# The ninth one-hot look-up of a recommendation tower moved ahead of the grams and widened to all four tiles

**Profiler page.** How to read it: one execution, slowest core, us unless ns; L and a number is a source line. 1 busy time by engine, 2 the same in 40 slices (tenths; PEclk the granted TensorE clock), 3 DMA queues, 4 the chain that set the end, 5 groups by cost and what they waited for, 6 DMA issues and landing times.

```text
span 116.7 us, 3696 instructions
## 1 busy us (share of the span) xinstructions
PE 101.2 (87%) x1533; PEld 81.7 (70%) x1533; DVE 83.8 (72%) x220; ACT 79.1 (68%) x155; POOL 70.7 (61%) x78
## 2 busy tenths in 40 slices
PE   5999999699898979969749999989997796896992
PEld 5999876466585747656648977867766685695981
DVE  2089999999999999876599595970659504768141
ACT  3199799999999999996693776840568303792130
POOL 2367777776777678777777777777777760000000
PEclk9999999999999999999999999999999999999999
DMA  2999999999999651992211222122222110000000
GB/s 37 287 273 300 266 251 238 218 245 242 220 295 376 239 140 45 263 313 59 63 46 45 60 55 53 45 51 66 55 51 66 46 45 22 6 6 8 0 0 1
DMA packets 6766, 14.87 MB, mean 127 GB/s; under 512 B 1943, under 2 KB 2584, under 8 KB 6749
## 3 DMA queue, kind: packets, MB, share of 16 engines
q1 hardware_dynamic: 4354, 9.53, 31.0%
q0 software_dynamic: 2240, 4.59, 15.5%
q10 hardware_dynamic: 154, 0.51, 1.3%
HBM read 14.62 MB, written 0.00 MB: 125 GB/s over the span
## 4 chain that ended last, share of the span: by engine, by line
PE 39%; ACT 31%; issue 11%; DVE 10%; POOL 4%; DMA 2%; DVEq 0%; POOLq 0%; ACTq 0%
ACT feat L412 9%; DVE z L440 9%; PE gram_ps L679 7%; ACT distance L563 6%; ACT table_hi L555 5%; PE h_ps L749 4%; PE h_ps L708 4%; ACT one_hot L566 4%; PE h_ps L747 4%; PE h_ps L709 3%; PE h_ps L712 3%; POOL rows_sb L383 3%; ACT z_hi L599 2%; ACT w_hi L571 2%; DMA rows_sb<-tbl,ids_sb 2%
## 5 line engine op out<-in xcount | busy, mean ns | idle before, releaser
L383 POOL DMA_INDIRECT rows_sb<-tbl,ids_sb x70 | 69.9, 998 | 24.5 <-issue 20.1
L477 DVE TENSOR_SCALAR_CACHE_REDUCE one_hot<-ids_spread_sb,row_number 125x512 fp32r<-125x512 int32 (+1 forms) x50 | 33.4, 729 | 4.4 <-DMA ids_spread_sb<-ids_by_table 4.4
L660 PE MATMUL fill_ps<-one_hot,table_hi 125*128 125x512 f32 (+1 forms) x72 | 21.1, 409 | 3.4 <-DVE one_hot L477 3.4
L440 DVE COPY z<-gram_ps 27x112 f32<-27x112 f32 x64 | 16.8, 262 | 5.8 <-PE gram_ps L679 5.0
L440 ACT COPY z<-gram_ps 27x112 f32<-27x112 f32 x64 | 15.4, 241 | 7.4 <-PE gram_ps L679 6.7
L412 ACT COPY feat<-fill_ps 128x512 f32<-128x512 f32 (+2 forms) x24 | 18.9, 841 | 2.2 <-PE fill_ps L642 1.4
L660 PEld LDWEIGHTS fill_ps<-one_hot,table_hi 125*128 125x128 f32 x72 | 12.0, 188 | 9.3 <-DVE one_hot L477 7.8
L664 PE MATMUL fill_ps<-one_hot,table_lo 125*128 125x512 f32 (+1 forms) x72 | 17.1, 379 | 0.0
L679 PEld LDWEIGHTS gram_ps<-feat 128*27 128x27 f32 x1024 | 10.8, 104 | 6.9 <-issue 5.4
L679 PE MATMUL gram_ps<-feat 128*27 128x27 f32 x1024 | 13.0, 193 | 2.6 <-ACT feat L412 1.6
L664 PEld LDWEIGHTS fill_ps<-one_hot,table_lo 125*128 125x128 f32 x72 | 13.0, 188 | 2.8 <-DVE table_lo L487 0.2
(11 more groups left out here) (65 smaller groups left out, 126.9 us busy)
## 6 DMA issues: line engine op xcount, KB each, us to landing
raw_sb<-tbl SPq DMA_DIRECT2D x7, 448.0 KB
ids_spread_sb<-ids_by_table SPq DMA_DIRECT2D x9, 256.0 KB, 8.5
rows_sb<-tbl,ids_sb POOLq DMA_INDIRECT x70, 5.6
raw_sb<-w SPq DMA_DIRECT2D x2, 512.0 KB, 5.4
h<-w SPq DMA_DIRECT2D x1, 512.0 KB, 7.5
w_sb<-w SPq DMA_DIRECT2D x1, 512.0 KB
raw_sb<-tbl ACTq DMA_DIRECT2D x1, 448.0 KB
h<-tbl SPq DMA_DIRECT2D x1, 448.0 KB
```

Source lines behind the costliest of these rows:

```text
L383: pool.indirect_dma_start(rows_sb[:, t % 2, i, :], None, tables[f], bass.IndirectOffsetOnAxis(ap=ids_sb[:, t, f:f + 1], axis=0),).then_inc ...
L440: last = copy_on(engine)(dst, src.rearrange("f s g -> f g s"))
L477: nc.vector.tensor_scalar(chunk, ids_looked_up(n), this_row, 0.0, ALU.is_equal, ALU.add, accum_out=hits[0:SPREAD, n, c:c + 1]).then_inc(on ...
L660: nc.tensor.matmul(into, table_hi[0:SPREAD, m % 2, c], one_hot_chunk(m, c), start=(c == 0), stop=False)
```

**Timings so far.**

| what | value |
|---|---|
| median of 3 runs | 118.68 us |
| the profiled execution, its own time | 118.58 us |
| its span | 116.7 us |
| TensorE busy | 101.2 us (87%) |
| VectorE busy | 83.8 us (72%) |
| ScalarE busy | 79.1 us (68%) |
| GpSimd busy, 70 gathers | 69.9 us, mean 998 ns |
| VectorE, TensorE, ScalarE in 20 to 30 us | 10.00, 8.36, 9.84 us of 10 |
| the same in 60 to 70 us | 8.53, 9.91, 6.46 us of 10 |
| cast z_hi<-z, x8 | mean 566 ns |
| granted TensorE clock | 0.998 |

**Computes.**

```python
# 512 samples; 26 embedding tables of 128 columns, with 1000 to 125000 rows
e = stack([tbl_f[ids[:, f]] for f in range(26)], axis=1)
all_emb = concatenate([bottom[:, None, :], e], axis=1)        # 512 x 27 x 128
gram = einsum('bfd,bgd->bfg', all_emb, all_emb)
z = gram[:, TRIU_I, TRIU_J]                                   # 351 pairs
h = concatenate([z, bottom], axis=1)                          # 512 x 479
h = maximum(h @ W_top1 + b_top1, 0)                           # 479 x 512
h = maximum(h @ W_top2 + b_top2, 0)                           # 512 x 256
y = h @ W_top3                                                # 256 x 1
```

**Modification.** The ninth table is looked up for all four tiles (`LATE_FROM = 0`), as the ninth of the look-ups ahead of the first gram, and no longer gathered; its load stands ahead of the loads of W1. One more group of gathered rows stands between the look-ups. The eighth table has two chunks by ScalarE, as the first seven. On ScalarE's queue the load of table 0 is issued behind the small product that makes `minus_row`. For the last tile the turn and the bias of tile 2 stand ahead of its first gram, layer two of tile 2 ahead of its second, and the last cast to `z_hi` is cut in two (3 and 4 of 7 chunks), with layer one waiting for the first part alone before its first three chunks.

```diff
--- before.py
+++ after.py
@@ -46,7 +46,7 @@
 FIRST_GATHERED = 1 + len(ONE_HOT)
 
 LATE_TABLE = GATHERED[-1]
-LATE_FROM = 2
+LATE_FROM = 0
 LATE_SAMPLES = BATCH // TILES * (TILES - LATE_FROM)
 LOOKED_UP = ONE_HOT + [LATE_TABLE]
 LATE = len(ONE_HOT)
@@ -60,13 +60,15 @@
 ROUNDS = 2
 Z_CHUNKS = -(-FEATURES // CLASSES)
 
+Z_FIRST = 3
+
 W1_PIECE = 2
 W1_PIECES = -(-Z_CHUNKS // W1_PIECE)
 HALF = P // 2
 
-TWO_BY_SCALAR = (0, 1, 2, 3, 4, 5, 6)
+TWO_BY_SCALAR = (0, 1, 2, 3, 4, 5, 6, 7)
 LOW_PART_AT = 4
-ALTERNATE = (7, 8)
+ALTERNATE = (8,)
 RAW_BUFFERS = 5
 IDS_BUFFERS = 4
 WARM_UP = 24
@@ -81,21 +83,23 @@
 def order_of_work():
 
     g = [[("group", t, k) for k in range(len(GROUPS))] for t in range(TILES)]
-    look_ups = [("one_hot", n) for n in range(len(ONE_HOT))]
+    look_ups = [("one_hot", n) for n in range(len(LOOKED_UP))]
     layer1, turn, layer2, bias, bottom = ([(kind, t) for t in range(TILES)] for kind in STAGES)
     gram = [[("gram", t, r) for r in range(ROUNDS)] for t in range(TILES)]
     last_turns = [("turn", LAST, half) for half in range(2)]
 
-    late = ("one_hot", LATE)
     items = [look_ups[0], ("bottom",)]
-    between = g[0] + g[1][:2]
+    between = g[0] + g[1][:3]
     for n, look_up in enumerate(look_ups[1:]):
         items += [look_up] + between[n:n + 1]
 
 
-    items += [gram[0][0], bottom[0], gram[0][1]] + g[1][2:] + [layer1[0], late]
+    items += [gram[0][0], bottom[0], gram[0][1]] + g[1][3:] + [layer1[0]]
     for t in range(1, TILES):
-        items += [gram[t][0], turn[t - 1], bias[t - 1], bottom[t], gram[t][1], layer2[t - 1]]
+        if t == LAST:
+            items += [turn[t - 1], bias[t - 1], gram[t][0], bottom[t], layer2[t - 1], gram[t][1]]
+        else:
+            items += [gram[t][0], turn[t - 1], bias[t - 1], bottom[t], gram[t][1], layer2[t - 1]]
         if t == 1:
             items += g[2] + [layer1[1]]
         elif t == 2:
@@ -106,8 +110,7 @@
 
 def order_of_loads():
 
-    return ([("table", n) for n in range(len(ONE_HOT))] + [("w1", i) for i in range(W1_PIECES)] +
-            [("table", LATE)])
+    return [("table", n) for n in range(len(LOOKED_UP))] + [("w1", i) for i in range(W1_PIECES)]
 
 
 STAGES = ("layer1", "turn", "layer2", "bias", "bottom_product")
@@ -117,7 +120,7 @@
 TURNS = [w for w in WORK if w[0] == "turn"]
 BEFORE_GRAM = sum(w in FILLS for w in WORK[:WORK.index(("gram", 0, 0))])
 
-W1_AFTER = [FILLS.index(("one_hot", len(ONE_HOT) - n)) for n in (3, 2, 2, 1)]
+W1_AFTER = [FILLS.index(("one_hot", len(LOOKED_UP) - n)) for n in (3, 2, 2, 1)]
 
 
 def emptied_by(n):
@@ -257,6 +260,7 @@
         gram_done = sem("gram_done")
         z_ready = [sem("z_ready_vector"), sem("z_ready_scalar")]
         z_hi_ready = sem("z_hi_ready")
+        z_hi_first_ready = sem("z_hi_first_ready")
         z_lo_ready = sem("z_lo_ready")
         layer1_done = sem("layer1_done")
         h1_ready = [sem("h1_ready_vector"), sem("h1_ready_scalar")]
@@ -295,22 +299,18 @@
 
             return ids_spread_sb[:, n % IDS_BUFFERS]
 
-        def late(tensor):
-
-            return tensor.rearrange("p (b t) -> p b t", t=TILES)[:, :, LATE_FROM:]
-
         def samples_looked_up(n):
-            return LATE_SAMPLES if n == LATE else BATCH
+            return BATCH
 
         def ids_looked_up(n):
-            return late(ids_bc(n)[0:SPREAD]) if n == LATE else ids_bc(n)[0:SPREAD]
+            return ids_bc(n)[0:SPREAD]
 
         def one_hot_chunk(n, c):
             return one_hot[0:SPREAD, n % 2, c, 0:samples_looked_up(n)]
 
         def like_ids(tensor, n):
 
-            return tensor.rearrange("p (b t) -> p b t", t=TILES - LATE_FROM) if n == LATE else tensor
+            return tensor
 
         def load_table(queue, n):
 
@@ -399,8 +399,7 @@
             elif item[0] == "one_hot":
                 src, dst = bank[:], feat[:, :, 1 + item[1]]
                 if item[1] == LATE:
-                    src = bank[:, 0:LATE_SAMPLES].rearrange("d (b t) -> d b t", t=TILES - LATE_FROM)
-                    dst = late(feat[:, :, FEATURES - 1])
+                    dst = feat[:, :, FEATURES - 1]
             elif item[0] == "turn":
                 empty_turn(engine, item, bank)
                 return
@@ -500,7 +499,7 @@
                     n = FILLS.index(item)
                     if emptied_by(n) == 0:
                         empty_fill(dve, 0, n)
-                    if item[0] == "one_hot" and item[1] + 2 < len(ONE_HOT):
+                    if item[0] == "one_hot" and item[1] + 2 < len(LOOKED_UP):
                         make_one_hot(item[1] + 2)
                     for i in range(W1_PIECES):
                         if W1_AFTER[i] == n:
@@ -517,8 +516,6 @@
                         nc.vector.tensor_tensor(round_of(z_lo[:, t % 2], r), z[:, :, :, r],
                                                 round_of(z_hi[:, t % 2].bitcast(F32), r),
                                                 ALU.subtract).then_inc(z_lo_ready, 1)
-                    if t == 0:
-                        make_one_hot(LATE)
                 elif item[0] == "layer1":
                     t = item[1]
                     for part, (bank, columns) in enumerate(layer1_parts(t)):
@@ -570,9 +567,9 @@
                 act.wait_ge(w1_loaded[i], 16)
                 nc.scalar.copy(w1_part(w1_hi, i), raw("w1", i)).then_inc(w1_hi_ready, 1)
 
-            load_table(act, 0)
             act.wait_ge(row_number_ready, 1)
             nc.scalar.mul(minus_row[:], row_number[:], -1.0).then_inc(minus_row_ready, 1)
+            load_table(act, 0)
             act.wait_ge(minus_row_ready, 1)
             act.wait_ge(one_ready, 1)
             split_table(0)
@@ -596,9 +593,12 @@
                     act.wait_ge(z_ready[1], ROUNDS * t + r + 1)
                     if t >= 2:
                         act.wait_ge(layer1_done, t - 1)
-                    nc.scalar.copy(round_of(z_hi[:, t % 2], r), z[:, :, :, r]).then_inc(z_hi_ready, 1)
-                    if t == 0 and r == ROUNDS - 1:
-                        split_table(LATE)
+                    if (t, r) == (LAST, ROUNDS - 1):
+                        nc.scalar.copy(round_of(z_hi[:, t % 2], r)[:, 0:Z_FIRST], z[:, 0:Z_FIRST, :, r]).then_inc(z_hi_first_ready, 1)
+                        nc.scalar.copy(round_of(z_hi[:, t % 2], r)[:, Z_FIRST:Z_CHUNKS],
+                                       z[:, Z_FIRST:Z_CHUNKS, :, r]).then_inc(z_hi_ready, 1)
+                    else:
+                        nc.scalar.copy(round_of(z_hi[:, t % 2], r), z[:, :, :, r]).then_inc(z_hi_ready, 1)
                 elif item[0] == "layer1":
                     t = item[1]
                     for part, (bank, columns) in enumerate(layer1_parts(t)):
@@ -703,8 +703,14 @@
                     pe.wait_ge(w1_lo_ready, W1_PIECES)
                 for bank, columns in layer1_parts(t):
                     into = bank[:, columns]
-                    pe.wait_ge(z_hi_ready, ROUNDS * (t + 1))
+                    if t == LAST:
+                        pe.wait_ge(z_hi_ready, ROUNDS * t + 1)
+                        pe.wait_ge(z_hi_first_ready, 1)
+                    else:
+                        pe.wait_ge(z_hi_ready, ROUNDS * (t + 1))
                     for g in range(Z_CHUNKS):
+                        if t == LAST and g == Z_FIRST:
+                            pe.wait_ge(z_hi_ready, ROUNDS * (t + 1))
                         nc.tensor.matmul(into, z_hi[:, t % 2, g], w1_hi[:, g, columns], start=False, stop=False)
                         nc.tensor.matmul(into, z_hi[:, t % 2, g], w1_lo[:, g, columns], start=False, stop=False)
                     pe.wait_ge(z_lo_ready, ROUNDS * (t + 1))
```

**Outcome.** The edit cost 7.8% of the run time.

| | before | after |
|---|---|---|
| median of 5 runs | 119.13 us | 130.41 us |
| ratio, 95% interval | | 1.078 (1.068 to 1.087) |
| the profiled execution, its own time | 118.58 us | 130.41 us |
| its span | 116.7 us | 128.6 us |
| granted TensorE clock, mean | 0.998 | 0.947 |

The forecast was slower, 121.7 us with a range to 123.2. The direction held; the size was about three times what was forecast (9.2 us by the ratio, against 3.0). The ratio uses the faster executions alone, of the changed kernel those that took 127.3 to 128.8 us; the profiled one took 130.41, so that its span grew by more than 9.2 us. All seven executions of the changed kernel lost clock (mean granted clock 0.934 to 0.986); where the falls lie is seen in the profiled one alone.

What follows compares the result with a forecast made beforehand. The prediction took VectorE and ScalarE as full in the front stage, with the middle sliding: 5.4 - 1.8 + 0.4 - 0.6 - 0.3 = +3.1 us, giving 121.7 us, range 119.8 to 123.2.

Steps and rivals of the forecast that it cites:

- Step 1: Front stage, VectorE and ScalarE full: ninth table takes one more 5.43 us period, first gram from 51.5 to about 56.9, +5.4.
- Step 2: Middle stage: removing the late half look-up, 2.2 us of TensorE work, gives nothing back; the stage simply slides.
- Step 3: Tile 3's rows: two of 70 gathers go, gaining only TensorE's wait for gathered rows, 1.8 us in two waits, -1.8.
- Step 4: Last tile: turn and bias before first gram +0.4, VectorE's turn work and wait gone between copy rounds -0.6, split cast -0.3.

Runs made afterwards that it cites:

- the last experiment: Changed kernel with table 0's load first, last tile's order and single cast as before, ten and seven idle transposes in TensorE's gaps: 122.62 us, ratio 1.032.

**Why the prediction was right in direction and wrong in size.**

**The main cause.** The changed kernel is 7.8% slower for three reasons, and the prediction saw one. (1) The full ninth look-up in the saturated front stage: with table 0's load first, the last tile as before, and idle products that kept TensorE's clock up, the kernel took 3.2% more than before (2.5 to 3.9; 122.62 against 118.89 us). (2) The load of table 0, issued behind a small product on ScalarE's queue, landed at 12.0 us instead of 5.9. This moved alone into the kernel before cost 4.8% (5.6 us, of which 1.6 us is a fall of the clock that came with it); put back alone in the changed kernel, it brought the 7.8% down to 5.5%. It is an edit of one line that the change's main purpose does not need. (3) The granted clock of TensorE fell to half twice in the middle, worth 2.3 and 1.1 us in the profile of the changed kernel (layer one of tile 0 took 7.34 us instead of 5.04, the stretch behind it 12.62 instead of 11.51). Against these stand 1.9 us between layer one of tiles 1 and 2 and 0.4 us net around tile 3. The costs overlap and can't be summed from the single runs; taken away one after the other, the load and then the clock falls, they leave 7.8, 5.5 and 3.2%, each known to about one point (the last also with the last tile as before, which made no difference that the times could tell).

**Step 1, "the ninth table takes one more period of the front stage, +5.4 us, so the first gram moves to 56.9 us": the term was right, the sum was not.** The period was again 5.43 us (table casts at 43.18 and 48.61 us). With the load first the first gram came at 56.6 to 57.5 us in five profiles. In the changed kernel it came at 61.99: this step failed, as it put the later issue of table 0's load at nothing, without a reason, and the runs showed 4.5 us at the first gram for it in the changed kernel and 5.2 us in the kernel before. The profile before held the warning: ScalarE's first table cast had waited for that transfer already, until 5.89 us. Its wait, and the start of the chain:

```profile
ACT table_hi L555 <- DMA raw_sb<-tbl: 2.5, 1, 2.5
```

```profile
5.87 5.07 PE h_ps L749 x24
10.94 1.84 PE fill_ps L660 x8
...
15.59 1.14 ACT table_hi L555
```

The chain before did not run over the load, but over TensorE's warm-up products and first look-up, for which ScalarE then waited 0.8 us. So the load had about 1 us of slack: it landed 6.2 us later, and table 2's cast, at 15.59 us before, came 5.1 us later.

The same wait after the change is the longest of any compute engine for a transfer in the whole span:

```profile
ACT table_hi L552 <- DMA raw_sb<-tbl: 9.8, 1, 9.8
```

**Step 2, "the removed half look-up gives nothing back, the middle stage simply slides": right on the chain, wrong on the clock.** Nothing came back, as forecast: the casts of the second layer's weights still set when tile 1's gram copies start, and with both gaps of TensorE filled the stretch from the end of tile 0's layer one to that of tile 1 took 11.51 us, the same as before. But the forecast took the clock as constant, and the 2.2 us of TensorE work that were called free had stood in a place where TensorE now waits. Without them it sat idle 1.6 us ahead of the first bias, waiting for VectorE's ones, and behind that gap the clock was at half.

The changed kernel, five stretches around the two falls (clock third from the end):

```profile
66.00:70.00 4.00, 1.67 (x74) 1.31 (x73) 2.26 (x10) 2.52 (x10) 3.09 (x4) 0.85 0.26 61
70.00:76.00 6.00, 5.31 (x13) 4.23 (x14) 1.90 (x3) 0.96 (x2) 4.48 (x6) 0.53 0.21 51
76.00:80.00 4.00, 3.91 (x140) 3.04 (x140) 0.68 (x1) 1.91 (x3) 3.08 (x4) 1.00 0.23 58
80.00:84.00 4.00, 2.37 (x8) 1.00 (x5) 3.71 (x11) 2.00 (x10) 3.09 (x4) 0.81 0.17 38
84.00:88.00 4.00, 3.97 (x141) 3.28 (x141) 1.70 (x5) 2.12 (x7) 3.09 (x4) 0.77 0.24 58
```

In each case TensorE is little busy first (1.67 of 4 us, 2.37 of 4), and the clock goes from 2.4 to 1.2 GHz. Seven transposes of the identity put into the second gap took that fall away, and the stretch behind it went from 12.87 to 11.58 us; ten more in the first gap took the first fall away, and layer one of tile 0 went from 6.6 to 5.0 us. Both were seen in two kernels. The Trainium skill, "TensorE: Matmul & The Clock Gate", section "Part 1: The HAM clock gate", says that the clock is gated by how busy the array has been recently, and that the moment of a change varies from run to run. With that the runs with and without filling agree. So do the executions of the kernel before, which lay at a mean clock of 1.0 or about 0.985; its profile has a 2.05 us gap ahead of layer one of tile 0 and no fall there. It stood at the edge: with table 0's load moved, behind a front that was 5 us late, the same gap (2.06 us) was followed by a fall, and all four executions of that kernel lost clock (0.972 or 0.986). What in the delayed front tips it is not shown. A pause of TensorE in tile 0's second gram round (1.22 us in the changed kernel, with no wait in the profile) does not explain it: the kernel before with the late load had no pause in that round and its clock fell, and the kernel with the look-up alone (table 0's load first, the old last tile) and both gaps filled had one of 0.98 us there and its clock held.

Less is shown of what the removed work did. The second fall stands in the profiles of all three kernels that leave the half look-up out and have that gap unfilled, and not in the profile of the kernel with the late load, which kept the half look-up there. But single executions differ. The profiles with one fall have a mean clock of 0.986, the one with two falls has 0.972. By that measure one execution of the changed kernel with the load first (0.985) had a single fall, and two with the half look-up kept (0.972) had two. What is shown is that filling the gap takes the fall away.

**Step 3, "two gathers fewer, of which only TensorE's 1.8 us of waiting for rows count": right, with a size nearer 1.4 us.** TensorE no longer waits for gathered rows, and the time from layer one of tile 1 to that of tile 2 fell from 15.11 to 13.24 us. With the load first it fell less, to 13.8 to 14.0 us, and with the last tile as before the stretch to tile 3's first gram gave another 0.2 to 0.3 us: about 1.4 us in all. Most of it needs no gather fewer: in the kernel before with the load late, which still has all 70, TensorE did not wait for rows either, and the two stretches were 1.1 us shorter.

**Step 4, the last tile, "+0.4 - 0.6 - 0.3 us": nearly right where the clock held.** The 0.4 us ahead of tile 3's first gram were measured as 0.4; behind it 0.65 us came back instead of 0.9. The net gain is 0.2 to 0.3 us instead of 0.5. In two profiles with the changed order the clock fell in the last tile, once behind a pause, and from tile 3's first gram to the end it took 19.31 and 21.40 us instead of 17.80.

Put together, the forecast terms without the last tile (5.4 - 1.8 = 3.6 us) stand beside 3.7 us (3.0 to 4.7) measured for the look-up alone with the clock held, so the direction was not luck. What failed is that one line of the diff was taken as neutral and that the clock was taken as constant.

**What to carry to other kernels.**

Read every line of a diff against the first waits of the profile, small reorderings too: a transfer that an engine already waits for at the start is on the path or close to it, and one microsecond of later issue was six of later landing here. A gap in TensorE's work that is off the chain may still cost clock; before calling the removal of work free, see what gap it leaves and what the clock does in the stretch behind. When the cost of a fall is in doubt, idle products into an unused bank in the suspected gap test it directly, but read the whole profile again, as they move what comes later too.

**What the runs showed that was not expected.**

- A load on ScalarE's queue issued 1.14 us later landed 6 us later: of its 154 packets 6 ran in 2 to 6 us, against 149 before, while the engines moved 120 GB/s instead of 234.
- TensorE paused for 1.0 to 1.7 us with no wait in the profile (1.22 us in tile 0's second gram round of the changed kernel, 1.71 us in tile 3's with the gaps filled, 1.57 us in layer two of tile 2 with the gaps filled and the old last tile). With seventeen instructions added the pause in tile 0 was gone in one kernel and 0.98 us in the other, and both had a new one in or near the last tile. Each time a packet of the instruction queue stands near it, but such packets stand in pause-free places as well, so the cause is open.
- The kernel before loses clock in some executions itself: of its seven timed executions beside the last experiment, those with a mean clock of 1.0 took 117.9 to 118.9 us, those at 0.985 or 0.986 took 118.8 to 121.7 us.
